# Expert slots of 256 rows with the first product turned, and its weights loaded for every slot

**Profiler page.** How to read it: one execution, slowest core, us unless ns; L and a number is a source line. 1 busy time by engine, 2 the same in 40 slices (tenths; PEclk the granted TensorE clock), 3 DMA queues, 4 the chain that set the end, 5 groups by cost and what they waited for, 6 DMA issues and landing times. The chain is left out here.

```text
span 1157.0 us, 27815 instructions
## 1 busy us (share of the span) xinstructions
PE 1077.8 (93%) x8102; PEld 937.7 (81%) x8103; DVE 678.4 (59%) x1587; ACT 586.0 (51%) x1423; POOL 608.2 (53%) x860
## 2 busy tenths in 40 slices
PE   5999999999999999999988999999999999999930
PEld 3788888888888888888776999998889999999930
DVE  4655667657667675675753555555545555555548
ACT  4666666666766666666612434343334334343415
POOL 1555767787776868767832343343334344344321
PEclk9999999999999999999989999999999999999975
DMA  8424254442533534234375436236556254652246
GB/s 247 136 92 147 74 174 141 151 165 96 184 128 131 177 112 169 82 136 156 116 237 185 128 80 170 36 78 169 150 128 169 36 151 99 163 155 43 35 152 152
DMA packets 96440, 154.19 MB, mean 133 GB/s; under 512 B 12816, under 2 KB 63376, under 8 KB 96400
## 3 DMA queue, kind: packets, MB, share of 16 engines
q1 hardware_dynamic: 72016, 124.16, 32.3%
q0 software_dynamic: 13872, 19.87, 9.7%
q10 hardware_dynamic: 10512, 9.65, 3.2%
HBM read 88.43 MB, written 65.22 MB: 133 GB/s over the span
## 5 line engine op out<-in xcount | busy, mean ns | idle before, releaser
L612 POOL TENSOR_TENSOR probs<-probs,row_rec 128x512 f32<-128x512 f32 x128 | 132.4, 1040 | 120.3 <-DVE row_rec L829 120.2
L1336 ACT ACTIVATE hid<-hid 128x512 f32<-128x512 f32 x142 | 89.8, 632 | 172.4 <-DVE hid L1398 172.4
L695 ACT ACTIVATE probs<-s_ps,neg_max 128x128 f32<-128x128 f32 x512 | 147.2, 385 | 42.8 <-DVE neg_max L892 42.8
L1473 PE MATMUL yo_ps<-w_hi,hT_hi 128*128 x568 | 165.1, 291 | 2.8 <-issue 1.6
L892 DVE TENSOR_REDUCE neg_max<-s_ps 128x4 f32<-128x512 f32 x128 | 82.4, 686 | 143.5 <-PE s_ps L1042 143.3
L1475 PE MATMUL yo_ps<-w_hi,hT_lo 128*128 x568 | 159.6, 281 | 0.0
L1474 PE MATMUL yo_ps<-w_lo,hT_hi 128*128 x568 | 159.2, 280 | 0.0
L208 POOL TENSOR_TENSOR cells<-cells 128x1 f32<-128x1 f32 x194 | 37.7, 194 | 225.1 <-DMA sum_dram<-y,token 97.2
L1331 ACT ACTIVATE hT_hi<-ht_ps 128x512 fp32r<-128x512 f32 x142 | 77.1, 595 | 118.9 <-PE ht_ps L1510 118.9
L1285 POOL DMA_INDIRECT sum_dram<-y,token x71 | 113.1, 1593 | 39.9 <-issue 32.2
L1398 DVE TENSOR_TENSOR hid<-h_ps,b_all 128x512 f32<-128x512 f32 x142 | 98.2, 692 | 60.1 <-PE h_ps L1475 42.7
(11 more groups left out here) (195 smaller groups left out, 2699.1 us busy)
## 6 DMA issues: line engine op xcount, KB each, us to landing
stage<-in_L_ffn_W SPq DMA_DIRECT2D x16, 1024.0 KB, 6.3
w_split<-piece_hi SPq DMA_DIRECT2D x64, 256.0 KB, 2.2
w_split<-piece_lo SPq DMA_DIRECT2D x64, 256.0 KB, 2.4
w_hi<-w_split SPq DMA_DIRECT2D x32, 512.0 KB, 3.5
w_lo<-w_split SPq DMA_DIRECT2D x32, 512.0 KB, 4.0
tile<-routed_in ACTq DMA_DIRECT2D x69, 129.0 KB, 2.1
tokens<-in_x SPq DMA_DIRECT2D x8, 512.0 KB, 3.5
x_bo<-in_x SPq DMA_DIRECT2D x8, 512.0 KB, 3.8
```

The costliest lines, as they stand in the source:

```text
L612: pool.tensor_tensor(probs[:, m % 2, a, :, :], probs[:, m % 2, a, :, :], row_rec[:, a, :].unsqueeze(2).to_broadcast([P, GB, P]), ALU.mult) ...
L695: last = nc.scalar.activation(probs[:, m % 2, a, b, :], s_ps[:, a, b, :], ACT.Exp, bias=neg_max[:, a, b:b + 1])
L1336: nc.scalar.activation(hid[:, 512 * a:512 * a + 512], hid[:, 512 * a:512 * a + 512], ACT.Gelu).then_inc(h_ready, 1)
L1473: mm(out, a_hi, b_hi, start=start, stop=False)
```

**Timings so far.**

| what | before |
|---|---|
| time, median of 3 runs | 1157.49 us (1154.31 to 1164.22) |
| the profiled execution's own time | 1158.71 us |
| its span, mean granted clock | 1157.0 us, 0.975 |
| TensorE busy, share of the span | 1077.8 us, 93% |
| VectorE, ScalarE, GpSimd busy | 678.4, 586.0, 608.2 us |
| first product of stage 2 starts at | 623.21 us |
| last scatter-add starts landing in the chain at | 1112.74 us |

**Computes.**

```python
# x (32, 128, 256), ctx (32, 128, 192); D = 256, 16 heads of 64, H = 1024, E = 8
x = x + attention(layernorm(x), ctx)
t = layernorm(x)
logits = t @ Wg + bg
top2_vals, top2_idx = top_k(logits, 2)
combine = sum over the 2 of softmax(top2_vals) * one_hot(top2_idx, E)
h = gelu(t @ W1[e] + b1[e])              # for the chosen experts e
y = h @ W2[e] + b2[e]
x = x + layernorm(t + sum_e combine_e * y_e) * gamma + beta
```

**Change tried.** A slot has 256 rows, in two subtiles of 128, and there are 39 of them. The first product is turned: W1 is stationary in blocks of 128 columns and the 256 rows move, so it comes out with hidden units in the partitions; GELU takes b1 as its per-partition bias there, and the transposes of the hidden rows are gone. VectorE makes both halves of the hidden rows. The product of slot s+1 with W1 stands ahead of the product of slot s with W2. W1 (2 MB, high and low) is loaded for each slot from ScalarE's queue, two slots ahead, at a fixed place of the ring; W2 stays loaded once for each expert. `w_split` lies in blocks of 512 columns, so that a contiguous element is 2 KB. The two biases of all experts are loaded once. The bias b2 is weighed on ScalarE, not on GpSimd. GpSimd issues two scatter-adds for each slot, each still after the one before.

```diff
-SLOTS = (2 * B * P + E * (P - 1) + E - 2) // P
+SUBS = 2
+TROWS = SUBS * P
+SLOTS = (2 * B * P + E * (TROWS - 1) + E - 2) // TROWS
-    w_split = nc.dram_tensor("w_split", (E * 4, P, WIDE), F32).ap()
+    w_split = nc.dram_tensor("w_split", (E * 4, WIDE // PIECE, P, PIECE), F32).ap()
...
+    def load_first(self, eng, j, row):
+        for n, to in enumerate((self.w1_hi, self.w1_lo)):
+            at = slice(j * WIDE, j * WIDE + WIDE)
+            one = row + n if isinstance(row, int) else eng.snap(row + n)
+            eng.dma_start(to[:, at].bitcast(F32).rearrange("p (c n) -> p c n", n=PIECE),
+                          self.w_split[bass.ds(one, 1), :, :, :].rearrange("a c p n -> p (a c) n")).then_inc(self.w1_in[j], 16)
     def load(self, eng, e, awaited=True):
-        for n, to in enumerate((self.w1_hi, self.w1_lo, self.w2_hi, self.w2_lo)):
+        for n, to in ((2, self.w2_hi), (3, self.w2_lo)):
...
         # GpSimd
+                for u in range(SUBS):
+                    if not (fixed and s < 1 and u < 1):
+                        pool.wait_ge(added, s * (16 * SUBS) + 16 * u)
+                    pool.wait_ge(y_ready, s * SUBS + u + 2)
+                    if not fixed:
+                        carry(pool, cells[:, 7 + u, :])
+                    pool.indirect_dma_start(
+                        out=sum_dram, out_offset=bass.IndirectOffsetOnAxis(ap=token[:, j, u:u + 1], axis=0),
+                        in_=y[:, j, u, :], in_offset=None, compute_op=ALU.add).then_inc(added, 16)
...
         # ScalarE
             def gelu(s):
+                at = from_table(act, tables.b1_at, s, (E - 1) * KH)
+                for m in range(KH):
+                    if m % 2 == 0:
+                        act.wait_ge(h_full, s * (KH // 2) + m // 2 + 1)
+                    i = nc.scalar.activation(hT[:, m, :], h_ps[:, m, :], ACT.Gelu, bias=b1_all[:, bass.ds(at + m, 1)])
+                    if m % 2 == 1:
+                        i.then_inc(h_ready, 1)
             def step(s, j, more=True):
                 gelu(s)
                 high_inputs(after)
                 keep_meta(after, 1 - j)
-                high_hidden(s)
                 if more:
                     load(after, 1 - j)
+                if more or s == SLOTS - 3:
+                    load_weights(s, j)
+                weigh_bias(s, j)
...
         # VectorE
+            def halves(s, j):
+                for q in range(KH // 2):
+                    part = slice(2 * q, 2 * q + 2)
+                    dve.wait_ge(h_ready, s * (KH // 2) + q + 1)
+                    nc.vector.tensor_copy(hT_hi[:, j, part, :], hT[:, part, :]).then_inc(hT_hi_ready, 1)
+                    dve.wait_ge(hT_hi_ready, s * (KH // 2) + q + 1)
+                    nc.vector.tensor_tensor(hT_lo[:, j, part, :], hT[:, part, :], hT_hi[:, j, part, :].bitcast(F32), ALU.subtract).then_inc(hT_ready, 1)
             def step(s, j, more=True):
+                if not (isinstance(s, int) and s < 2):
+                    outputs(before, j, 1)
+                halves(s, j)
                 if more:
                     low_inputs(s + 1 if isinstance(s, int) else dve.snap(s + 1))
+                if not (isinstance(s, int) and s < 1):
+                    outputs(ago, 1 - j, 0)
...
         # TensorE
+            def hidden(s, j):
+                pe.wait_ge(weights.w1_in[j], (s // 2 + 1) * 32 if isinstance(s, int) else s * 16 + (32 - 16 * j))
+                pe.wait_ge(rT_ready, s + 1)
+                for m in range(KH):
+                    for k in range(KD):
+                        cols = slice(j * WIDE + k * H + m * P, j * WIDE + k * H + m * P + P)
+                        i = three(h_ps[:, m, :], w1_hi[:, cols], w1_lo[:, cols], rT_hi[:, k, :], rT_lo[:, k, :], k == 0, k == KD - 1)
+                    if m % 2 == 1:
+                        i.then_inc(h_full, 1)
+            def outputs(s, j, at, needed):
+                pe.wait_ge(weights.came, needed)
+                for u in range(SUBS):
+                    if not (isinstance(s, int) and s == 0):
+                        pe.wait_ge(y_ready, s * SUBS + u)
+                    for k in range(KH):
+                        if u == 0 and k % 2 == 0:
+                            pe.wait_ge(hT_ready, s * (KH // 2) + k // 2 + 1)
+                        rows, cols = slice(u * P, u * P + P), bass.ds(at + D * k, D)
+                        i = three(yo_ps[:, u, 0:D], hT_hi[:, j, k, rows], hT_lo[:, j, k, rows], w2_hi[:, cols], w2_lo[:, cols], k == 0, k == KH - 1)
+                    i.then_inc(yo_full, 1)
+            def step(s, j, more=True):
+                at, needed = registers(s)
+                hidden(s + 1 if fixed else pe.snap(s + 1), 1 - j)
+                if more:
+                    transpose_inputs(s + 2 if fixed else pe.snap(s + 2), j)
+                outputs(s, j, at, needed)
```

More of the change, by code:

```diff
@@ L38 @@
 KH = H // P
-REGION = B * P + P
+SUBS = 2
+TROWS = SUBS * P
+REGION = B * P + TROWS
 ROW = D + 2
-SLOTS = (2 * B * P + E * (P - 1) + E - 2) // P
+SLOTS = (2 * B * P + E * (TROWS - 1) + E - 2) // TROWS
 assert SLOTS % 2 == 1
@@ L49 @@
 PIECES = 2 * WIDE // PIECE
-LOADED = 10 * 16
+LOADED = 4 * 16
 CONSTS = 10
@@ L55 @@
 assert sum(TAIL) == NG
-TILE_BITS = 7
-assert KD * H == KH * D and 1 << TILE_BITS == P
+TILE_BITS = 8
+assert KD * H == KH * D and 1 << TILE_BITS == TROWS
 EPS = 1e-5
@@ L168, in build, with __init__ @@
         tables = Tables(keep)
-        tile = keep("tile", [P, 2, ROW], F32)
+        tile = keep("tile", [P, 2, SUBS, ROW], F32)
         tile_in = [whole.enter_context(nc.semaphore(f"tile{j}_in")) for j in range(2)]
-        ring = Ring(nc, whole, keep, w_split, b1, b2)
+        ring = Ring(nc, whole, keep, w_split)
         attention(nc, x, ctx_in, Wq, Wk, Wv, Wo, bo, Wg, bg, beta, flat, sum_dram, routed_in,
-                  W1, W2, w_split, ident, cells, ring, tables, tile, tile_in)
+                  W1, b1, W2, b2, w_split, ident, cells, ring, tables, tile, tile_in)
         experts(nc, routed_in, ident, cells, ring, tables, tile, tile_in, sum_dram, gamma, flat)
 class Ring:
-    def __init__(self, nc, whole, keep, w_split, b1, b2):
+    def __init__(self, nc, whole, keep, w_split):
         self.w1_hi, self.w1_lo = keep("w1_hi", [P, RING * WIDE], F32R), keep("w1_lo", [P, RING * WIDE], F32R)
         self.w2_hi, self.w2_lo = keep("w2_hi", [P, RING * WIDE], F32R), keep("w2_lo", [P, RING * WIDE], F32R)
-        self.b1, self.b2 = keep("b1_all", [P, RING * H], F32), keep("b2_all", [P, RING * D], F32)
+        self.b1, self.b2 = keep("b1_all", [P, E * KH], F32), keep("b2_all", [P, E * D], F32)
         self.came = whole.enter_context(nc.semaphore("expert_in"))
-        self.w_split, self.b1_src, self.b2_src = w_split, b1, b2
+        self.w1_in = [whole.enter_context(nc.semaphore(f"w1_{j}_in")) for j in range(2)]
+        self.w_split = w_split
+    def load_first(self, eng, j, row):
[4 more added lines that the diff above has]
+                          self.w_split[bass.ds(one, 1), :, :, :].rearrange("a c p n -> p (a c) n")).then_inc(self.w1_in[j], 16)
     def load(self, eng, e, awaited=True):
@@ L198, in load @@
                     eng.wait_ge(self.came, done)
-                cols = slice(half * (WIDE // 2), half * (WIDE // 2) + WIDE // 2)
-                at = slice(r * WIDE + cols.start, r * WIDE + cols.stop)
-                eng.dma_start(to[:, at].bitcast(F32), self.w_split[4 * e + n, :, cols]).then_inc(self.came, 16)
+                at = slice(r * WIDE + half * (WIDE // 2), r * WIDE + half * (WIDE // 2) + WIDE // 2)
+                eng.dma_start(to[:, at].bitcast(F32).rearrange("p (c n) -> p c n", n=PIECE),
+                              self.w_split[4 * e + n, 2 * half:2 * half + 2, :, :].rearrange("c p n -> p c n")).then_inc(self.came, 16)
                 done += 16
@@ L220, in __init__ @@
         self.b2_at = keep("b2_at", [P, SLOTS], I32)
+        self.w1_row = keep("w1_row", [P, SLOTS], I32)
         self.end_slot = keep("end_slot", [P, E], I32)
@@ L256, in attention @@
 def attention(nc, x, ctx_in, Wq, Wk, Wv, Wo, bo, Wg, bg, beta, out, sum_dram, routed_in,
-              W1, W2, w_split, ident, cells, weights, tables, tile, tile_in):
+              W1, b1, W2, b2, w_split, ident, cells, weights, tables, tile, tile_in):
     with ExitStack() as ctx:
@@ L278, in attention @@
         pads, ids = sb("pads", [P, ROW]), sb("ids", [P, NG, GB, 2])
+        b1_rows = sb("b1_rows", [E * KH, P])
         wg = sb("wg", [P, KD, E])
@@ L384, in pad @@
             with eng.Fori(first, end) as e:
-                row = eng.value_load(tables.pad_row[0:1, bass.ds(e, 1)], min_val=0, max_val=E * REGION - P)
-                eng.dma_start(routed_in[bass.ds(row, P), :], pads[:, :]).then_inc(padded, 16)
+                row = eng.value_load(tables.pad_row[0:1, bass.ds(e, 1)], min_val=0, max_val=E * REGION - TROWS)
+                eng.dma_start(routed_in[bass.ds(row, TROWS), :].rearrange("(p u) n -> p u n", u=SUBS),
```

(172 more changed lines are left out.)

33 lines of the change are left out of this document (13 added, 20 removed).

**Forecast.** The prediction took TensorE to bound stage 2, with DMA engines and the scatter-adds close to that limit. From 1157.5 us it took 20 us for TensorE's gain and added 5 us for waits and the start: 1142 us, range 1122 to 1175 us.

**Effect.** New time over old: 1.047, so slower.

The changed kernel takes 1212.3 us, median of 4 runs (1204.21 to 1221.99), against 1157.49 us before: a ratio of 1.047, 95% interval 1.043 to 1.050. It is slower, by about 55 us. The profiled execution, the fastest of the four, took 1204.21 us, with a span of 1202.4 us against 1157.0 us before.

The account below looks back on a forecast made before the run.

Parts of the forecast that it names:

- TensorE's gain: Stage 2: 96 products and 4 transposes take 11.75 us a slot, 39 slots 458 us against about 478 us; gain 20 us.
- the sizing of the scatter-add: GpSimd in stage 2: two scatter-adds take 9.2 us of a slot's 11.75 us, growing to 11 us or more beside weights.
- The other side: Stage 2: scatter-adds of 6 us set slots of 13.4 us, 523 us in all, 1202 us; slower by over 1%: 0.25.
- DMA throughput: DMA engines in stage 2: 97 MB of weights take 298 us, scatter-adds 123 us; busy 421 of 458 us.
- The start: Start of stage 2 and slots waiting while W2 also loads: 5 us added together.

**Why the prediction was wrong.**

**The main cause.** The forecast was 1142 us; the kernel took 1212.3 us. The program starts each scatter-add into the one sum array only when the one before has landed. With W1 loaded for every slot (67 loads of 1 MB in 440 us) the median from issue to landing rose from 3.9 to 5.9 us, and with about 0.7 us ahead of its issue, and some landings of up to 9.6 us, the mean step over the stage was 6.60 us, and 6.92 us while the loads ran. Two steps, 13.2 us, are more than the 11.9 us that TensorE needs for a slot. Given a second array, so that two scatter-adds overlap, and with every load kept, the kernel took 1148.38 us, 0.991 of the kernel before (it leaves the second array out of its output); with the W1 loads left out, 1148.54 us.

**TensorE's gain: right.** The prediction put TensorE's work for a slot at 11.75 us and its gain at 20 us. With the W1 loads left out a slot took 11.8 us, with two arrays 11.9 us over most of the stage. With two arrays the scatter-adds ran 451.1 us from first to last, where 71 single ones had taken 474.3 us: 23 us less, where 20 were forecast.

**The failed step: the sizing of the scatter-add.** The prediction had 9.2 us for two of them without the loads, expected "11 us or more" beside the loads, and summed its forecast as if they stayed under TensorE's 11.75 us. Measured were 13.2 us over the stage, 13.8 us while the loads ran. Rows of the trace before could have warned. While that kernel loaded its weights, in halves and one after another, a scatter-add issued at 692.44 us landed by 697.75 us (timeline of GpSimd, 690 to 700 us):

```profile
692.44 1.58 POOL L1285 DMA_INDIRECT sum_dram<-y,token  x1 [0.47 <-issue]
...
697.75 0.19 POOL L208 TENSOR_TENSOR cells<-cells 128x1 f32<-128x1 f32 x1 [2.37 <-DMA sum_dram<-y,token]
```

These 5.3 us would make two steps 12.0 us with one load stream at most, and the longest landing of that stage took 6.5 us. The new loads come for every slot, and the scatter-adds that met them early paid most: those issued within 4 us behind the first load of a W1 pair landed after 7.0 to 8.9 us, those issued 6 to 9.5 us behind one after 4.0 to 5.0 us. A chain that has to fit under 11.75 us must be priced at the contended latency, not at the free one.

**The other side was named.** The prediction's strongest way to a loss, scatter-adds of 6 us, a slot of 13.4 us and 1202 us, is what happened, in mechanism and nearly in size; slower by over 1% had been given a chance of one in four.

**DMA throughput: not the limit.** The prediction had the DMA engines busy for 421 of 458 us (0.92) and feared waits for weights. Their share was 0.79 in the changed kernel from 660 to 1100 us, and TensorE shows no wait for W1. With two arrays they ran at 0.82 over the same stretch, with one wait of 2.6 us for a load.

**The start was under-priced.** 5 us had been put on the start and on waits beside W2. The first scatter-add came 10.8 us later than before (649.2 against 638.4 us): the first product of stage 2 starts 2.7 us later (625.86 against 623.21 us), and from there to the first scatter-add it is 23.3 us, against 15.2 us. In both kernels two products with W1 stand ahead of the first result, now of 256 rows each and not of 128. That takes back half of TensorE's gain. It is why even the kernels without the loss end at 0.99 of the time before and not at 0.98: with two arrays the first scatter-add came 12.6 us later than in the kernel before, and from first to last it was the 23 us less.

**How the pages bear on it.** The Trainium skill, DMA: Bandwidth & Descriptors, section "Queues, rings and completion order", says that each DMA engine takes turns among the queues that have work, a packet at a time. The landings of 3.8, 4.7 and 5.9 us with none, half and all of the W1 loads agree with it; the turns themselves are not seen in these traces. The Trainium skill, SBUF — State Buffer, section "SBUF: two separate sides", warns that VectorE's fp32 copies between SBUF buffers can hold up GpSimd while it writes the descriptors of its DMAs. By that the new copies of the hidden rows could be the cause. They are all in the kernel without the W1 loads, where the landing is 3.8 us, so they are not what stretched it here.

**What stays open.** No run separates waiting for a turn in the DMA engines from slower memory under the load. That the loads lengthen the landing is shown; where in its way is not.

**What to carry to other kernels.**

A chain of transfers that wait for one another is priced by latency, and here latency grew with what else was put on the DMA engines, from 3.8 to 5.9 us, before they were full (0.79). When a change takes work off the bounding engine and pays in traffic, look for such a chain, compare its contended step with the new, shorter period, and give it a second transfer in flight if the two come near.

A larger tile also delays the first result, here from 15.2 to 23.3 us behind the first product: count the fill of the pipeline as a term of the sum.

**What the runs showed of the hardware.**

A scatter-add of 128 rows of 1 KB landed after a median of 3.8 us where the DMA engines moved 77 GB/s in all and were busy for 0.39 of the time (no W1 loads), 4.7 us at 159 GB/s and 0.61 (half of them), and 5.9 us at 234 GB/s and 0.79 (all of them), with a longest of 9.6 us. Two at once, into two arrays, took a median of 8.1 and 7.1 us, at 243 GB/s and 0.82, and yet 75 of them were issued from 660 to 1100 us, against 64 one after another.
